# Layer norm of softmax attention applied by ScalarE, with a shift made by GpSimd

**Profiler page.** How to read it: one execution, slowest core, us unless ns; L and a number is a source line. 1 busy time by engine, 2 the same in 40 slices (tenths; PEclk the granted TensorE clock), 3 DMA queues, 4 the chain that set the end, 5 groups by cost and what they waited for, 6 DMA issues and landing times. The chain is left out here.

```text
span 1686.9 us, 40708 instructions
## 1 busy us (share of the span) xinstructions
PE 1568.1 (93%) x14759; PEld 947.6 (56%) x14759; DVE 1217.9 (72%) x4249; ACT 902.6 (54%) x1458; POOL 359.7 (21%) x532
## 2 busy tenths in 40 slices
PE   1899999999999896999999799999999996999999
PEld 0344444444444442666665477777777774666665
DVE  2888999899999782777776456566566655777775
ACT  1277777777777664444443355555555552444443
POOL 3144544444454333000001000000000001000000
PEclk9999999999999998999999799999999998999999
DMA  3646354444344410000000000000000000000000
GB/s 66 112 80 105 75 69 69 65 74 66 62 70 69 66 31 2 1 0 0 0 0 1 1 2 3 2 2 2 3 2 3 3 2 2 1 25 0 25 25 25
DMA packets 59972, 50.97 MB, mean 30 GB/s; under 512 B 8108, under 2 KB 58268, under 8 KB 59804
## 3 DMA queue, kind: packets, MB, share of 16 engines
q1 hardware_dynamic: 57332, 47.06, 16.9%
q10 hardware_dynamic: 2472, 1.67, 0.6%
HBM read 5.87 MB, written 4.19 MB: 6 GB/s over the span
## 5 line engine op out<-in xcount | busy, mean ns | idle before, releaser
L572 DVE CUSTOM_DVE_ANT_0 probs<-ps_max,mask_neg 128x512 bf16<-128x512 f32 (+3 forms) x1024 | 449.0, 482 | 74.5 <-PE ps_max L674 74.2
L494 ACT ACTIVATE probs<-ps_exp 128x512 f32<-128x512 f32 x640 | 348.8, 602 | 154.3 <-PE ps_exp L698 143.7
L674 PE MATMUL ps_max<-k_stack,q_stack 72*128 72x512 bf16 (+3 forms) x1024 | 257.2, 315 | 30.0 <-DMA k_stack<-parts 15.6
L1331 DVE TENSOR_TENSOR l_attn<-l_ps_attn,causal 128x1024 f32<-128x1024 f32 x128 | 156.8, 1225 | 167.1 <-PE l_ps_attn L1429 167.0
L698 PE MATMUL ps_exp<-q_stack,k_stack 75*128 75x512 bf16 (+3 forms) x1024 | 246.8, 304 | 12.7 <-DMA q_stack<-max_rows 9.5
L964 ACT ACTIVATE f_silu<-f_ps_gate 128x512 f32<-128x512 f32 x160 | 95.6, 597 | 231.0 <-PE f_ps_gate L1111 230.7
L1097 PEld LDWEIGHTS f_ps_out<-w_down,f_hidden 128*128 128x128 f32 x1280 | 165.3, 192 | 55.2 <-issue 38.4
L674 PEld LDWEIGHTS ps_max<-k_stack,q_stack 72*128 72x128 bf16 x1024 | 81.0, 99 | 180.1 <-DVE row_max L572 106.5
L1097 PE MATMUL f_ps_out<-w_down,f_hidden 128*128 128x128 f32 x1280 | 171.7, 278 | 2.5 <-DVE x_all L1038 2.5
L452 POOL TENSOR_SCALAR_AFFINE_SELECT probs<-probs 128x768 f32<-128x768 f32 x128 | 110.5, 863 | 285.7 <-ACT probs L494 285.7
L1111 PE MATMUL f_ps_gate<-f_xn_t,w_gate 128*128 128x512 f32 x320 | 171.0, 617 | 0.0
(11 more groups left out here) (152 smaller groups left out, 2243.9 us busy)
## 6 DMA issues: line engine op xcount, KB each, us to landing
q_stack<-parts SPq DMA_DIRECT2D x288, 64.0 KB
k_stack<-parts SPq DMA_DIRECT2D x279, 64.0 KB
out_x<-x_all SPq DMA_DIRECT2D x3, 1024.0 KB, 5.1
x_all<-in_L_attn_a_x SPq DMA_DIRECT2D x3, 256.0 KB, 10.9
q_stack<-max_rows ACTq DMA_DIRECT2D x32, 24.0 KB
k_stack<-parts ACTq DMA_DIRECT2D x9, 64.0 KB
out_x<-x_all SPq DMA_DIRECT2D x1, 512.0 KB, 3.2
out_x<-x_all SPq DMA_DIRECT2D x2, 256.0 KB, 2.9
```

The source lines that it names most:

```text
L494: act.activation(dst, src, ACT.Exp, scale=SCALE).then_inc(exp_done, 1)
L572: return dve.tensor_tensor_reduce(summed_rows((PP * p + n) % 3)[:, col:col + w], bank[:, col:col + w], g.mask_neg[:, T - w:T], 1.0, LOWEST ...
L674: return pe.matmul(bank[:, col:col + 128 * (j + 1)], qs[0:ROWS, hl, 128 * j:128 * j + 128], ks[0:ROWS, hl, 0:128 * (j + 1)], start=True, s ...
L1331: dve.tensor_tensor(attn[:, u % 2, k].rearrange("p r j t -> p (r j) t"), ps_attn[:, :, :].rearrange("p r (j t) -> p (r j) t", j=TILES), g. ...
```

**Old kernel.**

- device time, median of 3: 1687.06 us (1685.2 to 1689.94)
- the profiled execution, its own time: 1688.63 us
- its span in the profile: 1686.9 us
- mean granted TensorE clock: 0.982 of full speed
- TensorE matmul busy: 1568.1 us (93%)
- VectorE busy: 1217.9 us (72%)
- ScalarE busy: 902.6 us (54%)
- GpSimd busy: 359.7 us (21%)
- `xn` by VectorE (L643): 64 instructions, 14.1 to 545.3 us, median 336 ns

**Computes.**

```python
def _layernorm(x, axis=-1, eps=1e-05):
    m = jnp.mean(x, axis=axis, keepdims=True)
    v = jnp.var(x, axis=axis, keepdims=True)
    return (x - m) / jnp.sqrt(v + eps)

def _L0_attn_a_ref(x, W, b):                      # 16 heads of 8, causal
    qkv = jnp.einsum('btc,oc->bto', x, W) + b
    q, k, v = jnp.split(qkv, 3, axis=-1)
    ...
    att = jnp.einsum('bhtd,bhsd->bhts', q, k) / math.sqrt(D)
    att = jnp.where(causal, att, -jnp.inf)
    att = jax.nn.softmax(att, axis=-1)
    y = jnp.einsum('bhts,bhsd->bhtd', att, v)
    return y.transpose(0, 2, 1, 3).reshape(B, T, C)

x = x + _L0_attn_a_ref(_layernorm(x, axis=-1), L0_attn_a_W, L0_attn_a_b)
x = x + _L0_ffn_ref(_layernorm(x, axis=-1), ...)
x = x + _L0_attn_b_ref(_layernorm(x, axis=-1), ...)
x = x + _L0_ffn_ref(_layernorm(x, axis=-1), ...)
```

**Change tried.** VectorE's four `(x - mean) * rstd` instructions per batch go. GpSimd makes `shift = -mean * rstd` in two instructions behind the power, and ScalarE computes `rstd * x + shift` in the same step, one tile behind each of its first four exponentials. The aggregates of the next batch wait for the shift, since it reads the mean. The diff, complete:

```diff
--- before.py
+++ after.py
@@ -279,6 +279,8 @@
         ln_mv = sb("ln_mv", [128, TILES, 2])
         ln_var = sb("ln_var", [128, TILES])
         ln_rstd = sb("ln_rstd", [128, TILES])
+        ln_less = sb("ln_less", [128, TILES])
+        ln_shift = sb("ln_shift", [128, TILES])
         row_max = sb("row_max", [128, 2, TILES, HL])
 
 
@@ -305,6 +307,8 @@
         mv_done = sem("a_mv_done")
         var_done = sem("a_var_done")
         rstd_done = sem("a_rstd_done")
+        less_done = sem("a_less_done")
+        shift_done = sem("a_shift_done")
         xn_done = sem("a_xn_done")
         xn_turned = sem("a_xn_turned")
         xn_t_done = sem("a_xn_t_done")
@@ -442,6 +446,13 @@
                         pool.sem_inc(g.passed_pool, 1)
                         pool.tensor_tensor(ln_rstd[:, :], ln_var[:, :], g.half_power[:, :], ALU.pow)\
                             .then_inc(rstd_done, 1)
+                        pool.tensor_scalar(ln_less[:, :], ln_mv[:, :, 0], -1.0, None, ALU.mult).then_inc(less_done, 1)
+                        pool.wait_ge(rstd_done, upto(i, 2, b + 1))
+                        pool.sem_inc(g.passed_pool, 1)
+                        pool.wait_ge(less_done, upto(i, 2, b + 1))
+                        pool.sem_inc(g.passed_pool, 1)
+                        pool.tensor_tensor(ln_shift[:, :], ln_less[:, :], ln_rstd[:, :], ALU.mult)\
+                            .then_inc(shift_done, 1)
                     p = falls(i, s, 1, 0, NP)
                     if p is not None:
                         pool.wait_ge(exp_done, upto(i, PP * 16, PP * (p + 1)))
@@ -492,6 +503,17 @@
                                 dst = row[:, slot, 512 * (n % 2):512 * (n % 2) + 512]
                                 src = bank[:, :]
                             act.activation(dst, src, ACT.Exp, scale=SCALE).then_inc(exp_done, 1)
+                        b = falls(i, s, 8, -18, NB)
+                        if n < TILES and b is not None:
+
+                            if n == 0:
+                                act.wait_ge(rstd_done, b + 1)
+                                act.wait_ge(shift_done, b + 1)
+                                act.wait_ge(xn_turned, b)
+                            last = act.activation(xn[:, n, :], x_slot(g, i, b)[:, n, :], ACT.Identity,
+                                                  bias=ln_shift[:, n:n + 1], scale=ln_rstd[:, n:n + 1])
+                            if n == TILES - 1:
+                                last.then_inc(xn_done, 1)
                         u = falls(i, s, 4, -2, NU)
                         if n == 1 and u is not None:
                             act.wait_ge(max_turned, upto(i, 4, u + 1))
@@ -630,20 +652,10 @@
                         elif b is not None:
                             dve.wait_ge(stats_done, upto(i, 2, b + 1))
                             dve.sem_inc(g.passed_dve, 1)
+                            dve.wait_ge(shift_done, upto(i, 2, b))
                             for j in range(TILES):
                                 last = dve.bn_aggr(ln_mv[:, j, :], ln_stats[:, j, :])
                             last.then_inc(mv_done, 1)
-                        b = falls(i, s, 8, -18, NB)
-                        if b is not None and n < TILES:
-
-                            if n == 0:
-                                dve.wait_ge(rstd_done, b + 1)
-
-                                dve.wait_ge(xn_turned, b)
-                            last = dve.tensor_scalar(xn[:, n, :], x_slot(g, i, b)[:, n, :], ln_mv[:, n, 0:1],
-                                                     ln_rstd[:, n:n + 1], ALU.subtract, ALU.mult)
-                            if n == TILES - 1:
-                                last.then_inc(xn_done, 1)
                         b = falls(i, s, 8, -1, NB)
                         if b is not None and n == 0:
```

**Forecast.** TensorE (189.93 of 200 us busy) and VectorE (180.98) were taken as near their limit, with TensorE waiting for the masks. 1687 + 10 masks + 2 maxima + 1 start - 7 VectorE credit = 1693 us, range 1677 to 1706.

**After the run.** The edit cost 1.1% of the run time.

The changed kernel takes 1708.84 us (median of 4, 1706.54 to 1709.56) against 1688.5 us for the kernel before (median of 4, 1685.2 to 1694.94): ratio 1.0113, 95% interval 1.0081 to 1.0146. It is slower by 1.1%, about 20 us. Span of the profiled execution, the longest of the four: 1707.8 us, mean granted TensorE clock 0.979 of full speed.

A forecast was written before the change was run, and what follows sets the result against it.

The forecast's parts named there:

- the masks are late: Softmax stage: GpSimd's shift instructions delay the masks, and so TensorE's value matmuls, by nearly 0.7 us per batch: +10 us.
- the credit of a third of VectorE's 23 us: Softmax stage: of 23 us of instructions removed from VectorE, a third comes back where TensorE waits for it: -7 us.
- late maxima: ScalarE waits for the shift, its copy of the maxima slips over 1 us, three score banks hide most: +2 us.
- ScalarE's duration: Each of ScalarE's 64 added activations was estimated at 0.25 to 0.35 us, about 19 us in all.

The follow-up runs named there:

- both parts moved: Changed kernel, but GpSimd makes the shift behind the masks of its step and ScalarE applies the norm one step later: 1703.6 us, ratio 1.0067 to the kernel before.

**Why the prediction was wrong.**

The forecast was 1693 us, +6 us; measured was 1708.84 us, +20 us, ratio 1.0113. The direction was right, the size was not. Half of the loss or more is that GpSimd's masks come late: 9.5 us with GpSimd's two instructions alone, 14.9 us in the changed kernel once its waits for stored maxima were taken away. The rest is TensorE waiting for stored maxima that land late, with the falls of the clock behind these waits. In what follows a batch is eight steps of the softmax stage; its shortest length, where no wait for a transfer and no fall of the clock disturbs it, was 35.77 us in the kernel before.

- **Main cause, forecast and confirmed: the masks are late.** GpSimd's two instructions for the shift stand ahead of its masks of the probabilities, which TensorE's value matmuls wait for. Forecast: 0.7 us per batch, 10 us in all. With GpSimd's two instructions added alone, the shortest batch grew from 35.77 to 36.46 us and the kernel by 0.56% (0.32% to 0.81%), about 9.5 us.

- **A term that the forecast did not have: the half clock behind the late masks.** The transfers that fill `q_stack` and `k_stack` (64 KB each) were cut to an eighth of their bytes, so that TensorE no longer waited for stored maxima. The changed kernel then still lost 14.9 us against the kernel before with the same cut. Its trace shows, in 13 batches, 8.3 us of late masks and 4.8 us lost in three falls of the clock: TensorE stood 0.74 us for the masks and then ran about 3.3 us at 0.50 of its clock (1.2 GHz in place of 2.4). With GpSimd's two instructions alone two batches show the same; with these transfers cut and the masks on time, none did. In the profile of the changed kernel with full transfers one of four falls between 100 and 560 us stands behind the masks, and three behind waits of 1.8 to 2.1 us for transfers. The Trainium skill ("TensorE: Matmul & The Clock Gate", Part 1: The HAM clock gate) states that a clock gate sets TensorE's clock to 1.2 or 2.4 GHz by how busy the engine has been recently; the traces here agree, with 0.50 behind a wait and 1.00 in undisturbed stretches.

- **The step that failed: the credit of a third of VectorE's 23 us, -7 us.** Nothing came back. With the application left out altogether the kernel took 1.0022 of the time before (0.9992 to 1.0052), and its shortest batch was 0.1 us shorter. With the transfers cut to an eighth and ScalarE applying without a shift from GpSimd, the shortest batch was 35.77 us, as before, and the kernel took 1679.16 us where the one with VectorE applying took 1678.72. A VectorE busy 180.98 of 200 us looked like a second limit, but its freed time turned into waiting for TensorE's row scores (38.5 us before, 70.8 us after, between 100 and 560 us). The forecast had itself said that TensorE waits for the masks and has its own work around these instructions; no row stood behind the third.

- **The term that was mis-sized: late maxima, +2 us forecast.** The maxima go from ScalarE's copy by a 24 KB store into `q_stack`, and TensorE waits for the store. With ScalarE's part alone (it applies the norm, GpSimd makes no shift) the kernel lost 0.60% (0.32% to 0.88%), about 10 us, while its shortest batch stayed at 35.77 us; with the transfers into `q_stack` and `k_stack` cut to an eighth the same part lost 0.4 us. So it is not ScalarE's load that costs but a store that lands late among full transfers. In the kernel before TensorE waited 8.9 us for it between 100 and 560 us, after the change 20.1 us. Part of this has a known way: in every second unit of heads ScalarE starts the copy behind two applications, about 1 us later against the value matmuls, and the wait for these units grew from 0.4 to 7.5 us. The wait for the other units grew too, from 8.5 to 12.6 us, and in the trace with ScalarE's part alone that growth was the larger one (to 17.1 us); its cause is not shown. The Trainium skill ("DMA: Bandwidth & Descriptors", Queues, rings and completion order) says that each DMA engine takes turns among the queues it has work for; the runs agree as far as that the landing of the store, which ScalarE issues, depends on the bytes of the transfers, which are nearly all issued by SyncE.

- **ScalarE's duration, forecast 0.25 to 0.35 us each, measured 482 ns in the median.** The forecast scaled down an exponential of 512 columns to which the kernel gives neither a scale nor a bias from memory. The Trainium skill ("ScalarE: Activation LUTs", What ACT_TABLE_LOAD costs) gives 186 ns plus 0.833 ns per element, and about 93 ns more for each operand that is a column in memory; by it, as an estimate, this instruction with both takes 479 ns, and the trace agrees. It cost no time by itself, but two of them stand ahead of the copy.

- **The two halves together.** Alone they lost 0.56% and 0.60%, together 1.13%. Split so, each is about half. With the transfers cut the changed kernel keeps 14.9 of its 20 us, and split so the late masks with the clock behind them are the larger part and the late maxima the rest, about 5 us. The intervals, 4 to 6 us wide each way, do not allow a finer split.

What stays open: a kernel with the shift made behind the masks and the norm applied a step later still lost 0.67% (0.38% to 0.95%), though its shortest batch was 35.79 us. With the transfers cut it lost 0.7 us, so its loss too is in waits for transfers, here those of the units whose copy was not delayed against its step (17.8 us between 100 and 560 us, where the kernel before had 8.5). Why these land later was not found. The same was seen, at 11.1 us, with the application left out altogether, so VectorE's relief may have a part in it; no run tests that.

**What to carry to other kernels.**

A high busy share is no price. Before crediting relief to an engine, ask whether anything waits for it at that place. The length of an undisturbed period is a sharp measure: here it repeats to 0.05 us and showed that GpSimd's half of the change cost 0.7 us in every batch. It does not see what disturbed periods cost: ScalarE's half left it at 35.77 us and still lost about 10 us. A small instruction on an engine with room costs its full length, and the wait for its own semaphore, when it stands ahead of work that another engine is already waiting for. And a small store that is only just in time is a limit of its own: look at what is transferred beside it, and count the half clock that can follow a stall.

**What the runs showed of the hardware.**

- In the changed kernel with the transfers cut, a stall of TensorE of 0.74 us was followed in 3 of 13 batches by about 3.3 us at 0.50 of the clock (+1.6 us). One of 3.03 us, in the kernel with both parts moved, was followed by 4 us at 0.57 on the mean.
- Cutting the `q_stack` and `k_stack` transfers to an eighth of their bytes made the kernel before 0.74% faster (1678.72 us against 1689.63), though with full transfers the DMA engines are busy only 0.43 of the time between 200 and 400 us.
- On GpSimd a dependent pair of instructions on 128 x 4 elements takes 0.70 us of its queue: 0.23 and 0.20 us of work, 0.18 us waiting for the semaphore of the first, the rest between instructions.
